# A four-layer sequence stack on one core: the LSTM input's split at its slot's beginning, and another order of three ScalarE copies in every second slot

## What was changed

Two things move. The split of the LSTM's input, on ScalarE and on VectorE, goes from the middle of an even slot to its beginning: on ScalarE ahead of the queries' seed, on VectorE ahead of the LSTM's cell. And in even slots ScalarE does `seed_gates` and `keep_h2` ahead of `keep_gate_x`; in odd slots the order stays. No instruction is added or removed.

```diff
@@ scalar, for slot in range(SLOTS) @@
                 rnn_tanh_step(slot)
                 if slot + 1 < SLOTS:
                     seed_rnn(slot + 1)
+                v = step_of(slot, GATE_X)
+                if v is not None and v % 2 == 0:
+                    split_x2(v // 2)
                 u = step_of(slot, SCORES)
                 if u is not None:
                     seed_queries(u)
...
                 if t is not None:
                     lstm_gates(t)
-                v = step_of(slot, GATE_X)
-                if v is not None and v % 2 == 0:
-                    split_x2(v // 2)
                 keep_hidden(slot)
...
-                if v is not None:
+                if v is not None and v % 2 == 1:
                     keep_gate_x(v)
-                v = step_of(slot, LSTM - 1)
-                if v is not None:
-                    seed_gates(v)
+                s = step_of(slot, LSTM - 1)
+                if s is not None:
+                    seed_gates(s)
                 if t is not None:
                     keep_h2(t)
+                if v is not None and v % 2 == 0:
+                    keep_gate_x(v)
```

## The program it belongs to

```python
x = x + rnn(x, cond, Wx0, Wh0, b0)                 # h = tanh(h @ Wh + x_t @ Wx + b)
x = x + attention(x, cond, WQ, WK, WV, WO, ...)    # three neighbours and one relay
x = x + lstm(x, cond, Wx2, Wh2, b2)
x = x + rnn(x, cond, Wx3, Wh3, b3)

def lstm_step(carry, xw_t):                        # xw_t = x_t @ Wx + b
    prev_h, prev_c = carry
    a = xw_t + prev_h @ Wh
    i, f, o = sigmoid(a[:, :H]), sigmoid(a[:, H:2*H]), sigmoid(a[:, 2*H:3*H])
    g = tanh(a[:, 3*H:])
    next_c = f * prev_c + i * g
    next_h = o * tanh(next_c)
    return (next_h, next_c), next_h
```

## Baseline

| what | value |
|---|---|
| time, median of 3 runs | 761.23 us (760.56 to 763.19) |
| the profiled execution: its own time | 758.01 us |
| its span | 756.1 us, 12927 instructions |
| TensorE busy | 694.9 us (92%) |
| VectorE busy | 589.1 us (78%) |
| ScalarE busy | 448.9 us (59%) |
| GpSimd busy | 420.1 us (56%) |
| mean granted TensorE clock | 0.983 of full |
| chain of work that ended last, by engine | PE 68%, DVE 11%, ACT 10%, issue 7%, DMA 3%, POOL 1% |

### Profiler output for the unedited kernel

One profiled execution on the slowest core, in us unless ns is written; L12 is line 12 of the kernel. 1 busy time (PEld: TensorE's weight loads), 2 busy tenths in 40 slices (PEclk: granted clock), 3 DMA queues, 4 the chain that ended last, 5 costly groups with the idle time before them and its releaser, 6 DMA issues.

```text
span 756.1 us, 12927 instructions
## 1 busy us (share of the span) xinstructions
PE 694.9 (92%) x4222; PEld 477.0 (63%) x4222; DVE 589.1 (78%) x965; ACT 448.9 (59%) x1025; POOL 420.1 (56%) x452
## 2 busy tenths in 40 slices
PE   4797889999999999999999999999999999887875
PEld 2565667666676767576666767676766667564532
DVE  1389998888889798888888897988888888884221
ACT  3435456666667575766666675757666666655453
POOL 0018876566657566656666565766556665554001
PEclk9899999999999999999999999999999999999999
DMA  8533111001112021211111120212111111000000
GB/s 326 187 87 118 36 36 29 22 22 43 43 29 57 15 55 30 55 29 36 36 43 43 31 55 16 56 29 56 29 36 37 42 29 43 15 15 2 14 1 29
DMA packets 21474, 36.10 MB, mean 48 GB/s; under 512 B 3488, under 2 KB 11296, under 8 KB 20768
## 3 DMA queue, kind: packets, MB, share of 16 engines
q1 hardware_dynamic: 21408, 35.27, 17.1%
HBM read 14.29 MB, written 4.19 MB: 24 GB/s over the span
## 4 chain that ended last, share of the span: by engine, by line
PE 68%; DVE 11%; ACT 10%; issue 7%; DMA 3%; POOL 1%; SPq 0%; DVEq 0%; ACTq 0%; POOLq 0%
PE ps_lstm L808 14%; PE ps_k L829 7%; PE ps_k L831 7%; PE ps_k L830 6%; PE ps_rnn L779 4%; PE ps_o L829 4%; PE ps_o L830 4%; PE ps_o L831 4%; PE ps_rnn L786 3%; PE ps_q L829 3%; PE ps_q L830 3%; PE ps_q L831 3%; ACT gate_x L407 3%; PE ps_att L871 2%; PE ps_hid L797 2%
## 5 line engine op out<-in xcount | busy, mean ns | idle before, releaser
L308 POOL TENSOR_TENSOR att<-relay_weight,relay_d 128x512 f32<-128x512 f32 x64 | 68.3, 1066 | 115.9 <-DVE relay_weight L635 108.4
L808 PE MATMUL ps_lstm<-lstm_wh,h 128*64 128x512 f32 x512 | 122.4, 599 | 10.0 <-ACT h L436 7.7
L668 DVE TENSOR_TENSOR weighing<-ps_q,key 128x1536 f32<-128x1536 f32 (+1 forms) x84 | 113.4, 1370 | 8.2 <-DMA key<-key 4.3
L313 POOL TENSOR_TENSOR weighing<-weighing 128x512 f32<-128x512 f32 x64 | 86.0, 1344 | 58.0 <-DVE weighing L647 58.0
L647 DVE TENSOR_TENSOR weighing<-ps_w,key 128x1536 f32<-128x1536 f32 (+1 forms) x84 | 113.4, 1369 | 1.1
L675 DVE TENSOR_REDUCE score<-weighing 128x24 f32<-128x1536 f32 x64 | 112.2, 1753 | 2.2
L407 ACT ACTIVATE gate_x<-ps_k 64x512 f32<-64x512 f32 x128 | 75.9, 593 | 63.7 <-PE ps_k L831 62.9
L318 POOL TENSOR_TENSOR att<-weighing 128x512 f32<-128x512 f32 x64 | 83.8, 1309 | 9.5 <-POOL weighing L315 0.4
L315 POOL TENSOR_TENSOR weighing<-weighing,att 128x512 f32<-128x512 f32 x64 | 82.2, 1285 | 0.0
L358 ACT ACTIVATE rows<-ps_rnn 128x256 f32<-128x256 f32 (+1 forms) x80 | 27.1, 339 | 88.1 <-PE ps_rnn L786 87.6
L596 DVE SCALAR_TENSOR_TENSOR gates<-gates,cell 128x128 f32<-128x128 f32 x64 | 20.9, 326 | 73.3 <-ACT gates L427 73.2
(11 more groups left out here) (110 smaller groups left out, 1666.7 us busy)
## 6 DMA issues: line engine op xcount, KB each, us to landing
key<-key SPq DMA_DIRECT2D x128, 128.0 KB, 2.2
out<-X SPq DMA_DIRECT2D x16, 256.0 KB, 2.5
X<-x_in SPq DMA_DIRECT2D x10, 256.0 KB, 3.0
rnn_w<-rnn_in SPq DMA_DIRECT2D x2, 512.0 KB, 5.0
key<-wk_in SPq DMA_DIRECT2D x1, 1024.0 KB, 6.0
weighing<-wq_in SPq DMA_DIRECT2D x1, 1024.0 KB, 9.1
lstm_wh<-wv_in SPq DMA_DIRECT2D x1, 1024.0 KB, 12.3
X<-x_in SPq DMA_DIRECT2D x1, 1024.0 KB, 14.3
```

What stands on the lines that cost most here:

```text
L313: nc.gpsimd.tensor_tensor(mix[:, 0], mix[:, 0], mix[:, 1], ALU.add).then_inc(mix_pair, 1)
L668: last = nc.vector.tensor_tensor(prod[:, j:j + n], ps_q[:].unsqueeze(1).broadcast_to([P, n, HALF]), key[:, h, a:a + n], ALU.mult)
L808: last = nc.tensor.matmul(ps_lstm[half * N:(half + 1) * N], h2[:, k], lstm_wh[:, k, half], start=False, stop=(k == KT - 1), skip_group_che ...
```

## Measured

Change in run time: -0.56%.

The changed kernel takes 757.57 us (median of 6 runs, 755.27 to 758.82) against 760.98 us before: a ratio of 0.9944, 95% interval 0.9919 to 0.9969. So it is faster by 3.4 us, a little over half of what was forecast. The profiled execution took 755.27 us, the fastest of the six; that of the kernel before took 758.01 us, 3 us under its median. Readings by stage are of these single executions.

What follows compares the result with a forecast made beforehand. TensorE, with VectorE hardly less busy, bounds the full pipeline; the LSTM's step-after-step chain bounds the emptying. 761.2 - 9 (emptying) + 4 (full pipeline) - 1 (earlier h2 copy) gives about 755.3 us, between 750.0 and 760.0.

Steps and rivals of the forecast that it cites:

- emptying: Slots 66 to 75, where the LSTM's step-after-step chain sets the pace: the change saves about 9 us there.
- full pipeline: While TensorE is nearly always busy: split before cell delays gate projection 0.3 us in 13 even slots, some 4 us.
- earlier `h2` copy: In even full-pipeline slots without output projection it saves about 0.1 us each, 1 us in all.
- the two stages: Full pipeline and emptying (slots 66 to 75): the change costs some 4 us in the first, saves about 9 in the second.
- five waits for the split: In the emptying TensorE stands still for VectorE's half of the split: 9.2 us in all, the longest 2.6 us.
- the waits of 0.43 and 1.93 us in slots 66 and 68: TensorE's waits in these two slots of the emptying, counted as gained by the forecast.
- losing case: All 26 even full-pipeline slots lose 0.42 us, 11 us; emptying gives 8: 764 us; chance 0.09 (slower by over 0.3%).
- The step that failed: Full-pipeline even slots with output projection: VectorE's split, up to 0.42 us before the cell, makes the gate projection 0.3 us later.
- The 0.7 us of new wait for the hidden output: In the emptying, slot 74: TensorE will then wait some 0.7 us for the LSTM's hidden output, giving back part.

## Afterwards

### Why the prediction was right in its direction and range, and where its reasons failed

**The outcome.** By the traces the change gains 10.9 us in slots 70 to 75 and gives back 7.8 us elsewhere (another 0.5 us is a longer wait for the first loads); the medians differ by 3.4 us. The forecast was 761.2 - 9 (emptying) + 4 (full pipeline) - 1 (earlier `h2` copy) = about 755.3 us, within 750 to 760; 757.6 us were measured. The direction, the two stages and the range were right. The main cause of the gain is the earlier split: with the split alone moved the kernel took 755.6 us and slots 70 to 75 gained 10.0 us, with the new order of copies alone 759.5 us and 0.05 us.

**The gain in the emptying: right in its mechanism, too small in slots 70 to 75, too large in all.** The forecast counted TensorE's five waits for the split, 9.2 us, and expected about 9 us from slots 66 to 75. Slots 70 to 75 alone gave 10.9 us, since the clock came along: in slot 70 of the kernel before TensorE stood still for 1.63 us ahead of the gate projection and then ran it at half its clock, its matmuls 0.43 us apart and not 0.23. Slot 70 before (columns: stretch, us, busy time of the five engines, granted clock, DMA share, GB/s):

```profile
688.20:700.72 12.52, 9.70 (x62) 7.17 (x60) 3.85 (x8) 4.87 (x14) 4.63 (x7) 0.86 0.01 3
```

and with the change:

```profile
693.51:702.11 8.60, 8.09 (x62) 5.87 (x60) 4.63 (x8) 4.80 (x13) 3.85 (x6) 1.00 0.02 5
```

The same 62 matmuls, 3.9 us less: 1.6 is the wait for the split, 1.6 is TensorE's busy time, shorter at the full clock, and the rest is that 0.51 us of waits stand where 1.19 us for the attention stood. When the change was made only from slot 70 on, slots 70 to 75 still gained 10.2 us and the kernel took 751.2 us. Two things were not foreseen. While the attention still runs (slots 64 to 69) the change loses 1.1 us in all. The forecast had counted the waits of 0.43 and 1.93 us in slots 66 and 68 as gained, and these two slots did become 0.40 and 0.98 us shorter, but slots 64, 65 and 69 grew by 0.72, 0.58 and 1.19 us. In slot 65 TensorE's wait for the seed of `ps_k` went from 0.69 to 2.02 us. In slot 69 it now waits 3.35 us for the attention's output from GpSimd, for which it did not wait there before; the one such wait before was 1.19 us in slot 70. First the kernel before, slot 70, then the change, slot 69:

```profile
691.23 0.66 PE L871 MATMUL ps_att<-identity,att 128*128 128x128 f32 x4 [1.19 <-POOL att L318]
```

```profile
688.87 0.66 PE L873 MATMUL ps_att<-identity,att 128*128 128x128 f32 x4 [3.35 <-POOL att L318]
```

And the last three slots took 16.0 us and not 13.1, at a falling clock (below). Together -10.89 + 1.12 + 2.94 = -6.83 us: this term was mis-sized by some 2 us, and the net gain is even less than the 8 us that the prediction allowed the emptying in its losing case.

**The loss in the full pipeline: the size was right by luck, the reason was wrong.** The forecast was 0.3 us in each even slot with output projection, 4 us in all, because VectorE's half of the split stands ahead of the LSTM's cell there, which delays cell, tanh, keys' copy and the seed of `ps_k`. From slot 0 to slot 64 the loss was 3.7 us (0.39 + 3.12 + 0.18), and those slots did take 0.31 us longer. But with VectorE's half alone put back to its old place below slot 70 the loss stayed: four slots took 41.85 us, as with the change, and 41.55 before. The step that failed is the one that priced VectorE's half by itself in one slot. The full pipeline is a loop over four slots: TensorE's output projections, the LSTM's gates tanh in the slot behind them, then VectorE almost without a gap (in slots 44 to 46 of the kernel before none over 0.18 us) through two light slots to the cell in the third, tanh, keys' copy, seed, and TensorE again. VectorE's half sat once in this loop before (behind the hidden output, in slots 0 modulo 4) and sits once in it after (ahead of the cell, in slots 2 modulo 4). It moved 0.30 us from one stretch to the next and cost nothing. This was measured with ScalarE's half early; VectorE's half subtracts what ScalarE's half makes, so it cannot come ahead of it.

**The main cause of the loss is ScalarE's half in the slots 0 modulo 4.** There the early split waits for the attention's addition, which VectorE ends just then, and with the queries' seed behind it ScalarE starts the gates' tanh 2.07 us after the slot's beginning (the start of the first RNN's tanh) and not 1.72 (means of 11 slots). That start is on the loop. With VectorE's half late and ScalarE's half early in every even slot the loop took 41.85 us; with ScalarE's half put back in slots 0 modulo 4 too it took 41.53 us and the kernel 751.1 us, against 757.4 us. The early half in the slots 2 modulo 4 costs nothing: the tanh there starts 2.1 us after the beginning with and without it, and the loop of 41.53 us still has it, against 41.55 us before.

**The earlier `h2` copy.** Forecast as 1 us in the full pipeline; ScalarE's new order alone gave 0.25 us from slot 17 to 61, and with the split early 0.55 us: this term was too large. In slots 70 to 75 the traces show 0.9 us more with split and order than with the split alone (39.50 us against 40.38), which the medians do not confirm (757.6 and 755.6 us). The 0.7 us of new wait for the hidden output, an estimate, came as 0.70 us.

**What stays open.** Why slots 64 to 69 lose 1.1 us was not isolated. With the change from slot 70 on only they lose nothing; with VectorE's half late and ScalarE's early they lost 2.4 us, and with ScalarE's half put back in slots 64 and 68 too only 0.3 us. That points to ScalarE's half in these two slots; with VectorE's half early, as in the change, it was not tried. Whether the change brings the 2.9 us of the last three slots is open too (below).

### What to carry to other kernels

A wait that a trace shows in the emptying of a pipeline can be cured in those slots alone: the change from slot 70 on only took 751.2 us, the same change everywhere 757.6. Ahead of moving an instruction forward on an engine that has idle time, look at what it will wait for at its new place and at what stands behind it: an engine in strict order hands that wait on. And when the cost of a move is counted, follow it around the whole loop: what leaves one slot can be what enters another.

ScalarE is busy for 59% of the span, VectorE for 79%, TensorE for 92% (its weight loads 63%), and yet a start 0.35 us later on ScalarE set the price. The Trainium skill, in Perfetto Trace Analysis, section Identifying the Most-Contended Engine, takes the engine with the highest occupancy as the one to optimize first, TensorE being judged by its weight loads and the share of its peak that it reaches. By busy shares and weight loads ScalarE comes last of these three; here, with VectorE's half late, one copy on ScalarE, put back in every fourth slot, made the kernel 6.3 us faster by the medians (757.4 to 751.1 us, beside 760.9 and 761.2 us for the kernel before) and 5.6 us from slot 17 to 70 by the traces.

### What the runs showed of the hardware

The granted clock of TensorE gave and took. In the kernel before it was 0.81, 0.86 and 0.82 in slots 68, 70 and 72, each behind a wait for the split of 1.6 to 2.6 us, and 1.00 in slot 74 behind a wait of 2.59 us. With the change it was 1.00 in all of these, and in slot 69 too, where TensorE waits 3.35 us. With the order of copies alone changed, the same 2.59 us ahead of the split's matmuls in slot 74 came with 0.82. At the end it is the other way round. Slots 76 and 77 of the kernel before:

```profile
738.59:744.44 5.85, 3.60 (x28) 1.84 (x30) 1.73 (x6) 2.40 (x9) 0.59 (x1) 1.00 0.00 0
744.44:749.86 5.42, 3.28 (x26) 1.42 (x22) 1.43 (x5) 1.91 (x7) 0.59 (x1) 1.00 0.00 0
```

and of the changed one:

```profile
733.01:739.24 6.23, 3.98 (x28) 2.27 (x30) 1.72 (x6) 2.40 (x8) 0.59 (x1) 0.92 0.01 3
739.24:746.62 7.38, 5.24 (x26) 2.11 (x22) 1.43 (x5) 1.92 (x7) 0.59 (x1) 0.73 0.00 0
```

The matmuls and the two waits for the hidden output, 2.09 us each, are the same in both, and in these two traces only the changed kernel fell to the lower of the two levels, 1.2 GHz: its eight LSTM matmuls in slot 77 took 3.0 us in the chain and not 1.7. All five experiments too were longer than the kernel before from slot 76 to 79, by 1.3 to 3.0 us. So the same wait does not always bring the same clock, and why it falls there was not tested. One trace of each kernel cannot say whether the change brings it: among 21 executions of the kernel before, the mean granted clock lay between 0.974 and 0.990 and the time between 756.1 and 764.5 us.
